# Cross-attention with a feed-forward tail: maxima in bursts of half-height matmuls, and one more low half on VectorE

## The diff under test

- The maxima's matmuls contract over 64 partitions instead of 128: high half of the queries times high half of the keys. Even ones use partitions 0 to 63 (`k_hl`), odd ones partitions 64 to 127, for which a new copy `k_up` of the high keys is moved there by DMA.
- They are issued in bursts of four into the four banks of `ps_m` (three before): at slots 0, 4 and 9 of a pair's maxima, and the 65 last keys at slot 11, into bank 0. VectorE reduces two banks with one instruction, so a pair has 7 reductions instead of 13.
- `ps_o` has one bank instead of two. A pair's first `p_kv` waits for the normalisation of the pair before, and the first two follow each other at step 7, with none at step 6.
- `LO_D` is (2, 8, 11) instead of (2, 9): VectorE forms three low halves a pair, GpSimd ten.
- `max_row` and `copy_row` move from step 11 to 10, `negate_max` from step 10 to 9. Two slots of the key preparation on GpSimd move from tile 8 to 7.
- Small vectors of the feed-forward tail now lie in `k_up`; in start-up the folds use other banks, and a wait on them moves.

```diff
@@ -34,16 +34,20 @@
 MW_ORDER = (0, 2, 1, 3)
 SPLIT_MT = tuple((mt, w, x) for mt in range(2) for w, x in SPLIT)
 LAG = 6
-MX_OPS = 13
+MX_OPS = 7
+MX_DONE = 13
+MX_BURST = {0: 0, 4: 1, 9: 2}
+MX_TAIL = 11
+MX_READ = {0: 0, 1: 1, 4: 2, 5: 3, 9: 4, 10: 5, 11: 6}
 EARLY = 3
-LO_D = (2, 9)
+LO_D = (2, 8, 11)
 LO_P = tuple(t for t in range(KT) if t not in LO_D)
 KC = 130
 ONE, HIGH, LOW = 0, 1, DC + 1
 OW = DC + 1
 HALVES = (slice(0, 8), slice(8, KT))
 PREP_OPS = 10
-KEY_SLOTS = {(0, 8): 0, (0, 12): 1, (1, 6): 2, (1, 12): 3, (2, 8): 4,
+KEY_SLOTS = {(0, 7): 0, (0, 12): 1, (1, 6): 2, (1, 12): 3, (2, 7): 4,
              (2, 12): 5, (3, 4): 6, (3, 12): 7, (4, 4): 8, (4, 12): 9}
 HIGH_SLOTS = {(2, 2): 0, (4, 8): 1}
 ROOT_SLOT = (3, 1)
@@ -80,6 +84,7 @@
         cosn, sinn, raw, rot = (tables[:, i * KT * DC:(i + 1) * KT * DC].rearrange("p (t d) -> p t d", t=KT) for i in range(4))
         k3 = [sb(f"k3_{i}", [128, KT, KC], F16) for i in range(2)]
         k_hl = [sb(f"k_hl{i}", [128, LP], F16) for i in range(2)]
+        k_up = [sb(f"k_up{i}", [128, LP], F16) for i in range(2)]
         k_hx = [sb(f"k_hx{i}", [128, LP], F16) for i in range(2)]
         qq = [sb(f"qq{i}", [128, 2, QW], F16) for i in range(4)]
         q_hi = [sb(f"q_hi{i}", [128, S], F16) for i in range(2)]
@@ -135,7 +140,8 @@
         d2s = [w[:, 2 * HID:4 * HID].rearrange("p (t m) -> p t m", t=HB) for w in dw]
         aggs, bcs = sb("aggs", [128, 2, DM]), sb("bcs", [128, 2, DM])
         ogs, obs = sb("ogs", [128, DM]), sb("obs", [128, DM])
-        ig8, ib8, pg8, pb8, ab8, db8, bb8 = (sb(k, [B, DM]) for k in ("ig8", "ib8", "pg8", "pb8", "ab8", "db8", "bb8"))
+        ig8, ib8, pg8, pb8, ab8, db8 = (k_up[i // 3][0:B, 2 * (i % 3) * DM:2 * (i % 3 + 1) * DM].bitcast(F32) for i in range(6))
+        bb8 = sb("bb8", [B, DM])
         d1bs = sb("d1bs", [128, HB])
         sels = sb("sels", [B, B, 128])
         u_all = big[:, 0:B * XB]
@@ -149,9 +155,9 @@
         st8, mv8, ve8, sd8, rs8 = sb("st8", [B, 6]), sb("mv8", [B, 2]), sb("ve8", [B, 1]), sb("sd8", [B, 1]), sb("rs8", [B, 1])
-        ps_m = ctx.enter_context(nc.psum_tensor("ps_m", [128, 3, 512], F32))
+        ps_m = ctx.enter_context(nc.psum_tensor("ps_m", [128, 4, 512], F32))
         ps_s = ctx.enter_context(nc.psum_tensor("ps_s", [128, 2, 512], F32))
-        ps_o = ctx.enter_context(nc.psum_tensor("ps_o", [128, 2, 512], F32))
+        ps_o = ctx.enter_context(nc.psum_tensor("ps_o", [128, 1, 512], F32))
         ps_x = ctx.enter_context(nc.psum_tensor("ps_x", [128, 512], F32))
         ps_xh = ps_x[:, :].bitcast(F16)
...
@@ -198,8 +204,8 @@
         def key_half(i):
             return slice(0, 1024) if i == 0 else slice(1024, LP)
-        def sums(r):
-            return ps_o[:, r, 0:2 * ST * OW].rearrange("p (h s c) -> p h s c", h=2, s=ST)
+        def sums():
+            return ps_o[:, 0, 0:2 * ST * OW].rearrange("p (h s c) -> p h s c", h=2, s=ST)
         def probs(t):
             return pr[:, t, :] if t < KT - 1 else pr_last[:, :]
@@ -269,6 +275,7 @@
             def move_keys(n, par, i):
                 sp.wait_ge(kt_copied, n * 2 + (i + 1))
+                sp.dma_start(k_up[par][64:128, key_half(i)], k_hl[par][0:64, key_half(i)]).then_inc(in_ku, 16)
                 sp.dma_start(k_hx[par][0:64, key_half(i)], k_hl[par][0:64, key_half(i)]).then_inc(in_kx, 16)
             move_queries(0, 0)
...
@@ -531,7 +538,7 @@
                             move_high((p + 2) % NP, g + 2)
                         if t == 8 and started:
                             ctx_high(g - 1)
-                        if t == 11 and not (last(n) and p == NP - 1):
+                        if t == 10 and not (last(n) and p == NP - 1):
                             copy_row(p + 1, g + 1)
                         if t == 12 and not last(n) and p == 3:
                             copy_keys(n + 1, 1 - par, 0)
...
@@ -676,20 +683,30 @@
                                    start=(i == 0), stop=(i == len(SPLIT_MT) - 1))
                 mm.then_inc(q_done, 1)
-            def maxima(par, p, g, j):
-
-                if not (g == 0 and j < 3):
-
-                    pe.wait_ge(mx_read, g * MX_OPS + {0: -3, 1: 0, 2: -1, MX_OPS - 1: MX_OPS - 2}.get(j, j - 2))
-                if j < MX_OPS - 1:
-                    a = (j // 3) * 128
-                    c = (j % 3) * 512
-                    mm = pe.matmul(ps_m[:, j % 3, :], qq[p % 4][:, 0, a:a + 128], k_hl[par][:, c:c + 512], start=True, stop=True)
-                else:
-                    for i in range(4):
-                        mm = pe.matmul(ps_m[:, 1, i * LAST:(i + 1) * LAST], qq[p % 4][:, 0, i * 128:(i + 1) * 128],
-                                       k_hl[par][:, L - LAST:L], start=True, stop=True)
+            def maxima(par, p, g, b):
+
+                if not (g == 0 and b == 0):
+                    pe.wait_ge(mx_read, g * MX_OPS + 2 * b)
+                for i in range(4):
+                    a, c = (4 * b + i) // 3, (4 * b + i) % 3
+                    r = slice(0, 64) if i % 2 == 0 else slice(64, 128)
+                    keys = (k_hl, k_up)[i % 2][par][r, c * 512:(c + 1) * 512]
+                    mm = pe.matmul(ps_m[:, i, :], qq[p % 4][r, 0, a * 128:(a + 1) * 128], keys, start=True, stop=True)
+                    mm.then_inc(mx_done, 1)
+
+            def maxima_tail(par, p, g):
+
+                pe.wait_ge(mx_read, g * MX_OPS + 5)
+                for i in range(4):
+                    mm = pe.matmul(ps_m[:, 0, i * LAST:(i + 1) * LAST], qq[p % 4][:, 0, i * 128:(i + 1) * 128],
+                                   k_hl[par][:, L - LAST:L], start=True, stop=True)
                 mm.then_inc(mx_done, 1)
+
+            def maxima_slot(par, p, g, s):
+                if s in MX_BURST:
+                    maxima(par, p, g, MX_BURST[s])
+                if s == MX_TAIL:
+                    maxima_tail(par, p, g)
             def max_row(g):
@@ -710,25 +727,26 @@
             pe.wait_ge(dve_const, 2)
             for i in range(2):
                 keys_turned(0, 0, i, first_key_bank(i))
+            pe.wait_ge(ql_done, 2)
             for p in range(4, NP):
                 fold_out(p)
-            pe.wait_ge(ql_done, 2)
             pe.wait_ge(kt_copied, 2)
+            pe.wait_ge(in_ku, 32)
             pe.wait_ge(in_qq[0], QQ_DMAS)
-            for j in range(MX_OPS):
-                maxima(0, 0, 0, j)
+            for j in range(KT):
+                maxima_slot(0, 0, 0, j)
+            pe.wait_ge(fold_low, 8)
             max_row(0)
             pe.wait_ge(in_qq[1], QQ_DMAS)
             for j in range(EARLY):
-                maxima(0, 1, 1, j)
-            pe.wait_ge(fold_low, 8)
+                maxima_slot(0, 1, 1, j)
             def p_kv(n, par, p, t):
                 g = n * NP + p
-                d = sums(p % 2)
-                if t == 0 and not (first(n) and p < 2):
-                    pe.wait_ge(ctx_norm, g - 1)
+                d = sums()
+                if t == 0 and not (g == 0):
+                    pe.wait_ge(ctx_norm, g)
                 pe.wait_ge(p_done, g * KT + (t + 1))
                 for q in range(4):
                     pe.matmul(d[:, q // 2, q % 2, :], probs_hi(t)[:, q * 128:(q + 1) * 128], k3[par][:, t, 0:OW],
@@ -820,13 +838,14 @@
                         pe.matmul(ps_s[0:r, j % 2, :], k_hx[par][:, c], qq[p % 4][:, 1, :], start=False, stop=True).then_inc(st_done, 1)
                         if ahead and t < KT - EARLY:
-                            maxima(par if p < NP - 1 else 1 - par, p + 1, g + 1, t + EARLY)
+                            maxima_slot(par if p < NP - 1 else 1 - par, p + 1, g + 1, t + EARLY)
                         if t >= KT - EARLY and not (last(n) and p >= NP - 2):
                             if t == KT - EARLY:
                                 pe.wait_ge(in_qq[p % 2], n * (QQ_DMAS * 4) + QQ_DMAS * ((p + 2) // 2 + 1))
                                 if p == NP - 2:
                                     pe.wait_ge(kt_copied, n * 2 + 4)
-                            maxima(par if p < NP - 2 else 1 - par, p + 2, g + 2, t - (KT - EARLY))
+                                    pe.wait_ge(in_ku, n * 32 + 64)
+                            maxima_slot(par if p < NP - 2 else 1 - par, p + 2, g + 2, t - (KT - EARLY))
                         if p == 2 and t == 0 and not first(n):
                             project(1 - par, n * NP - 1, (1,))
@@ -836,7 +855,7 @@
                         if t == 3 and not (last(n) and p >= NP - 2):
                             take_x((ql_done, g + 3))
                             queries(n if p < NP - 2 else n + 1, (p + 2) % NP, g + 2)
-                        if t == 11 and ahead:
+                        if t == 10 and ahead:
                             take_x((mrow_copied, 2 * (g + 2)))
                             max_row(g + 1)
                         if last(n) and p == NP - 1 and 1 <= t <= NP - 2:
@@ -850,7 +869,10 @@
```

(56 more changed lines are left out.)

## The computation

```python
x = x + xattn(layernorm(x), ctx_512, ...)      # x: (8, 256, 256), ctx_512: (8, 1601, 64)
x = x + ffn(layernorm(x), ...)                 # one row of each batch through four steps, then gates

def xattn(hidden_q, kv_c, ...):
    q_hk = (hidden_q @ Wq.T).reshape(b, s, H, K)
    q_big = einsum('bshk,hkq->bshq', q_hk, w_kc_q)
    kv_rope = kv_c * cos[None] + rotate_half(kv_c) * sin[None]
    q_r = einsum('bshq,hqr->bhsr', q_big, W_qr)
    k_r = einsum('bld,hdr->bhlr', kv_rope, W_kr)
    attn = softmax(einsum('bhsr,bhlr->bhsl', q_r, k_r), axis=-1)
    ctx_c = einsum('bhsl,bld->bhsd', attn, kv_rope)
    ctx_lat = einsum('bhsd,hkd->bshk', ctx_c, w_kc_kv)
    return ctx_lat.reshape(b, s, H * K) @ Wo.T
```

## Where the time went without the edit

| | |
|---|---|
| time, median of 3 runs | 1097.28 us (1096.03 to 1097.4) |
| profiled execution | 1095.04 us, span 1093.2 us |
| granted TensorE clock, mean | 0.959 of full speed |
| PE busy | 1021.6 us (93%), 14398 matmuls |
| DVE busy | 888.4 us (81%) |
| ACT busy | 670.8 us (61%) |
| POOL busy | 862.0 us (79%) |
| chain that ended last | PE 86%, DVE 8%, DMA 2% |

### One profiled run, no edit

The page is one execution under the profiler, slowest core; times in us unless marked ns, Lnnn a source line. Parts: engine busy times, 40 slices in busy tenths (PEclk is TensorE's granted clock), DMA queues, the critical chain, the costliest instruction groups (busy, mean ns, idle before and its releaser), DMA issues.

```text
span 1093.2 us, 34571 instructions
## 1 busy us (share of the span) xinstructions
PE 1021.6 (93%) x14398; PEld 692.0 (63%) x14398; DVE 888.4 (81%) x1552; ACT 670.8 (61%) x1259; POOL 862.0 (79%) x854
## 2 busy tenths in 40 slices
PE   5898999999999999999999999999999999999471
PEld 3455666766676666766676666666676667667240
DVE  7788888788878888788878888888878887888548
ACT  3565666576656766576657666676657665666323
POOL 0378988898899978897889889897889786888613
PEclk9989999999999999999999999999999999999555
DMA  9410111011111111111101111011101130110002
GB/s 345 127 33 19 31 29 41 21 31 27 40 23 26 28 27 41 19 31 29 42 20 30 24 41 26 21 31 30 40 20 32 25 102 22 24 25 12 1 1 77
DMA packets 76825, 44.15 MB, mean 40 GB/s; under 512 B 42167, under 2 KB 73718, under 8 KB 76222
## 3 DMA queue, kind: packets, MB, share of 16 engines
q1 hardware_dynamic: 65982, 35.39, 12.5%
q10 hardware_dynamic: 10688, 6.56, 2.1%
HBM read 17.27 MB, written 2.10 MB: 18 GB/s over the span
## 4 chain that ended last, share of the span: by engine, by line
PE 86%; DVE 8%; DMA 2%; issue 2%; ACT 1%; ACTq 1%; SPq 0%; DVEq 0%
PE ps_s L819 16%; PE ps_s L820 16%; PE ps_m L687 15%; PE ps_o L737 9%; PE ps_o L744 9%; PE ps_o L734 9%; PE ps_x L675 4%; PE ps_x L761 3%; DMA plo_all<-wkr_t_dram 1%; PE ps_x L790 1%; DVE mx L1012 1%; DVE xnt L1115 1%; PE ps_m L690 1%; DVE k_hx L933 1%; DMA qq<-q_lo 1%
## 5 line engine op out<-in xcount | busy, mean ns | idle before, releaser
L216 POOL TENSOR_TENSOR plo_all<-big 128x512 f16<-128x512 f32 x640 | 687.8, 1096 | 154.1 <-ACT big L522 151.9
L1012 DVE TENSOR_REDUCE mx<-ps_m 128x1 f32<-128x512 f32 (+1 forms) x832 | 539.4, 664 | 144.0 <-PE ps_m L687 129.1
L522 ACT ACTIVATE big<-ps_s 128x512 f32<-128x512 f32 x768 | 456.3, 597 | 303.6 <-PE ps_s L820 287.0
L819 PE MATMUL ps_s<-qq,k_hl 128*128 128x512 f16 (+1 forms) x832 | 316.8, 381 | 1.2 <-ACT big L522 0.9
L820 PE MATMUL ps_s<-qq,k_hx 128*128 128x512 f16 (+1 forms) x832 | 316.4, 380 | 0.0
L687 PE MATMUL ps_m<-k_hl,qq 128*128 128x512 f16 x768 | 293.3, 383 | 6.1 <-DVE mx L1012 5.9
L734 PEld LDWEIGHTS ps_o<-k,big 128*128 128x128 bf16 x3072 | 190.0, 98 | 132.7 <-issue 0.6
L744 PE MATMUL ps_o<-k,plo_all 128*128 128x65 f16 x3072 | 218.5, 193 | 1.4 <-DVE plo_all L216 1.4
L737 PE MATMUL ps_o<-k,big 128*128 128x64 f16 x3072 | 219.3, 193 | 0.0
L734 PE MATMUL ps_o<-k,big 128*128 128x65 f16 x3072 | 218.5, 193 | 0.0
L216 DVE TENSOR_TENSOR plo_all<-big 128x512 f16<-128x512 f32 x128 | 162.9, 1273 | 0.0
(11 more groups left out here) (186 smaller groups left out, 836.4 us busy)
## 6 DMA issues: line engine op xcount, KB each, us to landing
qq<-q_hi SPq DMA_DIRECT2D x128, 32.0 KB, 1.9
qq<-q_hi ACTq DMA_DIRECT2D x128, 32.0 KB, 1.9
qq<-q_lo SPq DMA_DIRECT2D x128, 32.0 KB, 1.9
tables<-kv_dram SPq DMA_DIRECT2D x8, 384.0 KB
xs<-x_dram SPq DMA_DIRECT2D x4, 512.0 KB, 12.6
big<-wq_dram SPq DMA_DIRECT2D x1, 2048.0 KB, 14.3
big<-wo_t_dram SPq DMA_DIRECT2D x1, 2048.0 KB, 18.4
tables<-d_w_dram SPq DMA_DIRECT2D x2, 1024.0 KB, 6.5
```

The lines of the kernel that those rows point to most:

```text
L216: eng.tensor_tensor(probs_lo(t)[0:r, :], probs(t)[0:r, :], probs_hi(t)[0:r, :], ALU.subtract).then_inc(done, 1)
L522: act.activation(probs(t)[0:r, :], ps_s[0:r, (p * KT + t) % 2, :], ACT.Exp, scale=1.0 / SC).then_inc(p_done, 1)
L819: pe.matmul(ps_s[0:r, j % 2, :], k_hl[par][:, c], qq[p % 4][:, 0, :], start=True, stop=False)
L1012: dve.tensor_reduce(o, i, AX.X, ALU.max).then_inc(mx_read, 1)
```

## Expected

The prediction took TensorE alone to set the pace between start-up and the closing feed-forward chain, with VectorE coming close after the change. From 1097 us it took 82 for pairing and added 27 for waits, 1042, predicting 1043 us, range 1020 to 1080.

## Timing with the edit

The kernel now needs 1.8% less time.

The changed kernel takes 1077.32 us (1076.11 to 1078.54) against 1097.15 us before: ratio 0.9819, 95% interval 0.9802 to 0.9837. It is 20 us faster, where 54 us were forecast; the time lies inside the forecast range of 1020 to 1080, near its upper end, and the gain is little more than a third of the forecast. The profiled execution took 1076.73 us, with a span of 1074.6 us.

The account below looks back on a forecast made before the run.

Parts of the forecast that it names:

- TensorE sets the pace: Between start-up and the closing feed-forward chain TensorE alone sets the pace, busy 129.73 of 130 us from 690 to 820 us.
- half-height neighbours run together: In the maxima's matmuls, two neighbours over 64 rows, on opposite array halves and in different banks, run together.
- Removes six times 0.214 us, 1.28 us a head pair, 82 us: Maxima's matmuls: pairing saves six of twelve a head pair, 82 us over 64, leaving TensorE about 13.7 us.
- I allow 0.4 us a head pair, 27 us: Gain returned as TensorE waits, from VectorE at 94%, bursts needing banks read out, one bank of sums, and low halves.
- small and early: DMA copies of the keys: called small and early, with no time of their own in the sum.
- the third low half by its mean of 1.27 us: On VectorE, one more low half a head pair adds 1.27 us to its load.
- The sum: Whole kernel: 1097 - 82 + 27 = 1042 us, predicted as 1043 us.
- VectorE's load: VectorE per head pair: 12.6 us, less 1.0 us by six two-bank reductions, plus 1.27 us, together 12.9 us.
- The way to the slower side: Half-height matmuls run one after another, TensorE keeps 15.0 us, waits add 0.1 to 0.2: about 1106 us; chance slower 0.10.

## Afterwards

### Why the prediction was half right

- **TensorE sets the pace, and half-height neighbours run together: right.** The twelve full-height matmuls of a head pair cost 0.214 us each, and two half-height ones were to run at the same time. In the trace both matmuls of a pair start within 0.01 us of each other, on opposite halves of the array, and the next pair follows after 0.22 us, the time of one 512-column matmul. So 128-row matmuls gave way to pairs at half the cost. The Trainium skill, "TensorE: Matmul & The Clock Gate", section "Measured speedup vs the span model", gives a few nanoseconds between tiles of a pack; by that rule the pair starts together, and the trace agrees.
- **"Removes six times 0.214 us, 1.28 us a head pair, 82 us": this is the step that failed.** It counted the matmuls that pairing saves and put the change of height at nothing. Between a 128-row and a 64-row matmul, in either direction, TensorE's next start came 0.31 us after the last instead of 0.22 us, and the next weights were not loaded beside the running matmul. Three bursts of four have six such ends a head pair, at 0.095 us each 0.57 us, some 36 us over 64 head pairs. This is the main cause of the small gain: it leaves 46 of the 82 us. The kernel with only the height put back took 1115.4 us against 1077.3 us, so the height was worth 38 us. With the same matmuls in six bursts of two the time rose to 1106.1 us. With VectorE relieved (its reductions reading half of their columns), joining two of the three bursts took it from 1061.0 to 1050.7 us. The Trainium skill, "TensorEngine Tiling (Array Packing)", section "Key Properties", says that a change of the tiling mode, not of the tile alone, drains TensorE; the gaps at both ends of each burst agree with it, at 0.10 us each.
- **"I allow 0.4 us a head pair, 27 us" for waits: the right kind, somewhat too much** (0.4 us for 64 head pairs is 26 us). Everything in the change but the height costs 18 us: with full-height matmuls in the new order the kernel took 1115.4 us against 1097.5 us. Of this about 5 us is start-up, where the first burst waits some 3 us for the new copy of the keys; the prediction had called those copies "small and early". Another part is the single bank of sums, which the prediction had named: TensorE stands idle until VectorE has normalised the pair before, which it never did with two banks. That is 10.2 us in the kernel with full-height matmuls and 11.2 us in the changed one, each with one stop of about 5 us early on, where the kernel before also stops for some 3 us for another reason. Halving VectorE's reductions brought this wait down to 0.5 us and took 16 us off the changed kernel, 3.5 of them in start-up. So the bank costs time where VectorE reaches the normalisation late, and by the trace nine of its ten stops in the changed kernel end within 5 us after a low half on VectorE that took 3.0 to 6.3 us instead of 0.7, drawn out beside GpSimd's work. Long low halves alone are not enough: with halved reductions and one burst of eight and one of four there were 24 of over 1.8 us, and the wait for the bank was 0.6 us; VectorE was busy there for 340 of 480 us instead of 426. The prediction priced the third low half by its mean of 1.27 us and said nothing of how far single ones stretch. A kernel with only the second bank put back was not run, so what that bank alone is worth is not shown.
- **The sum.** Where 82 us less for the height and 27 us more for the rest were forecast, 38 and 18 us were measured; the height fell 44 us short and the rest came 9 us cheaper, which is why the forecast of 1043 us missed by some 34. Both sizes come from the same kernel with full-height matmuls, so that they add up to the measured gain proves nothing. The 38 us have to be held against other readings: 46 us on paper, 44 us from a burst that is 0.23 us shorter 192 times, 41 us from the 0.64 us by which a head pair in the middle of the kernel is shorter (14.51 against 15.15 us). Where the few us between these figures went was not settled.
- **VectorE's load: right.** 12.9 us a head pair were forecast; it was busy for 425.57 of 480 us, which at 14.5 us a head pair is also 12.9 us. A reduction of two banks took 1217 ns where 1.20 us were estimated. It holds 21% of the chain of waits, but relieved from 89% to 65% busy it gave back only 16 us.
- **The way to the slower side** (half-height matmuls one after another, 1106 us) did not happen. That the kernel with bursts of two took just that time is chance in the number, though near in kind: there the matmuls do run side by side, but the changes of height cost as much as the pairing saves (0.63 us around a pair, where two full-height matmuls need 0.65).

### What to carry to other kernels

Before matmuls are cut to half height so that two run together, count how often TensorE changes between heights, and price each change from a timeline: here 0.10 us each. From the start of the matmul before to the start of the one behind, a pair of 512-column matmuls took 0.63 us instead of 0.65, which saves nothing; four took 0.85 us instead of 1.08; twelve in a row took 1.71 us, where thirteen steps of 0.216 us at full height would be 2.81. Then ask what else stood in the gaps that a regrouping opens: one burst of twelve lost its saving again, because a step without other work then waited for ScalarE. And measure the enabling parts (banks, copies, order) together without the idea: here they cost 18 us, about half of the 38 us that the idea brought. When a second bank is given up, look at how late the engine that must empty the only one comes to it.

### What the runs showed of the hardware that was not expected

- The change of height costs 0.10 us in both directions, in bursts of two, four, eight and twelve alike, and the profile puts it down to "issue" or to a semaphore: with VectorE relieved, the reduction that a burst needed had ended 1.0 us before it or earlier in all 144 bursts looked at, and each still came 0.31 us after the matmul before.
- In the changed kernel the granted clock stayed longer at its lower level after start-up. From 62 to 66 us it was 0.50, where it was 1.00 before. From 95 to 100 us TensorE was busy for 2.65 us, before for 4.50 us, and from 100 to 110 us the clock then was 0.66 instead of 0.83. Busy time from 60 to 120 us before and then after (the column ahead of the DMA share is the clock):

```profile
60.00:120.00 60.00, 55.66 (x769) 36.07 (x768) 52.53 (x77) 36.14 (x68) 51.50 (x50) 0.97 0.09 22
```

```profile
60.00:120.00 60.00, 52.44 (x697) 30.01 (x698) 49.45 (x54) 34.81 (x64) 44.88 (x44) 0.89 0.08 19
```

  A mean of 0.97 and 0.89, with levels of 1.2 and 2.4 GHz, is 3.6 us and 13.2 us at the lower one: some 10 us more at half speed, in which TensorE does about 5 us less work. What this adds to the kernel's time was not measured.
- VectorE's low halves (128x512) wait for GpSimd. The shortest took 0.67 us. Every one of more than 1.8 us, 25 of 192 in the changed kernel and 8 of 128 in the kernel before, ended 0.55 to 0.59 us after the end of a GpSimd operation. One took 6.33 us, past several GpSimd operations in a row. With halved reductions only one of 192 was so long. The mean from 400 to 1000 us was 1265 ns before, 1068 ns in the changed kernel, 927 ns with halved reductions and, with one burst of eight and one of four beside these, 1227 ns. That the two engines hold each other up is read from the ends of these instructions; no run took GpSimd's work away, and why GpSimd keeps its turn so long stays open.
